# A feed-forward block with adapters: three pieces of work in another order

## The edit

VectorE makes the low part of the first weight piece ahead of the low part of the first x piece, and TensorE takes the products with it in that order. VectorE and ScalarE do `t_part(0)` ahead of `b_part(0)` (VectorE) and `b_part(1)` (ScalarE), and TensorE runs one more product of the short tile ahead of `adapters(0)` and `adapters(1)`. In tile 4 VectorE adds the first gate's sum ahead of the split of tile 5's weights (`quarters`).

```diff
--- before.py
+++ after.py
@@ -512,8 +512,8 @@
             for i in range(2):
                 a_part(i)
             b_part(0)
+            t_part(0)
             b_part(1)
-            t_part(0)
             w_part(2)
             silu_part(0)
             silu_part(1)
@@ -768,16 +768,18 @@
 
             dve.wait_ge(first_landed[0], 16)
             nc.vector.tensor_copy(w_hi[0][:, 0, :, :], w_raw[0][:, 0, :, :]).then_inc(w0_hied, 1)
-            for k in range(KT):
-                x_part(0, k)
-                if k:
-                    dve.wait_ge(w_hied, k)
-                else:
-                    dve.wait_ge(w0_hied, 1)
+            def first_part(k):
                 nc.vector.tensor_tensor(w_lo[0][:, k, :, :], w_raw[0][:, k, :, :], w_hi[0][:, k, :, :].bitcast(F32),
                                         SUB).then_inc(w_loed, 1)
-                if k == 0:
-                    number_rows()
+
+            dve.wait_ge(w0_hied, 1)
+            first_part(0)
+            x_part(0, 0)
+            number_rows()
+            for k in range(1, KT):
+                x_part(0, k)
+                dve.wait_ge(w_hied, k)
+                first_part(k)
             dve.wait_ge(mask_made, 3)
             nc.vector.tensor_copy(mask[2 * Q:P, :], mask[0:2 * Q, :]).then_inc(mask_made, 1)
             for k in range(KT):
@@ -789,9 +791,9 @@
             b11, b12, b21, b22 = x_sum_raw[1], x_sum_raw[3], x_sum_raw[4], x_sum_raw[2]
             nc.vector.tensor_tensor(b11, b12, b11, SUB).then_inc(xs_made, 1)
             nc.vector.tensor_tensor(b12, b22, b12, SUB).then_inc(xs_made, 1)
-            b_part(0)
             dve.wait_ge(mask_made, 4)
             t_part(0)
+            b_part(0)
             b_part(1)
             up_part(0)
             w_part(2)
@@ -870,10 +872,12 @@
                     add_sum(j - 1, 1)
                     act_sum(j - 1, 0)
                     times_up(j - 1, 1)
-                if j + 1 < FT:
+                if SUMS < j < FM:
                     quarters(j + 1)
                 add_sum(j, 0)
-                if j > SUMS:
+                if j == SUMS:
+                    quarters(j + 1)
+                else:
                     act_sum(j - 1, 1)
                 if j + 2 < FT:
                     b_part(j + 2)
@@ -1037,11 +1041,15 @@
                         pe.wait_ge(w0_hied, 1)
                     for g, ps in enumerate(banks):
                         mm(ps[:, :], w_hi[0][:, k, g, :], xt_hi[:, k, cols_of(h)], start=k == 0, stop=False)
+                    if k == 0:
+                        pe.wait_ge(w_loed, 1)
+                        for g, ps in enumerate(banks):
+                            mm(ps[:, :], w_lo[0][:, 0, g, :], xt_hi[:, 0, cols_of(h)], start=False, stop=False)
                     pe.wait_ge(x_loed, h * KT + k + 1)
                     for g, ps in enumerate(banks):
                         mm(ps[:, :], w_hi[0][:, k, g, :], xt_lo[:, k, cols_of(h)], start=False, stop=False)
                     pe.wait_ge(w_loed, k + 1)
-                    if k < KT - 1:
+                    if 0 < k < KT - 1:
                         for g, ps in enumerate(banks):
                             mm(ps[:, :], w_lo[0][:, k, g, :], xt_hi[:, k, cols_of(h)], start=False, stop=False)
                     if h == 1 and k == 1:
@@ -1125,9 +1133,9 @@
             for n in range(3):
                 short_unit(1, 0, n)
             short_unit(1, 1, 0)
+            short_unit(1, 1, 1)
             adapters(0)
             adapters(1)
-            short_unit(1, 1, 1)
             short_unit(1, 1, 2)
             weights(4, 0)
             weights(4, 1)
```

## The program it belongs to

```python
x, idx          # x [8, 128, 512]; idx [8]: which adapter each batch entry uses
def cond(x):    # F = 1376, adapter rank 16, SCALE = 0.5
    def lora_add(base, inp, A, B):
        t = einsum('bri,bni->bnr', A[0][idx], inp)
        return base + einsum('bor,bnr->bno', B[0][idx], t) * SCALE
    gate = lora_add(einsum('bnh,fh->bnf', x, W_gate), x, A_gate, B_gate)
    up   = lora_add(einsum('bnh,fh->bnf', x, W_up),   x, A_up,   B_up)
    act  = silu(gate) * up
    return lora_add(einsum('bnf,hf->bnh', act, W_down), act, A_down, B_down)
w = (weight_q - zero_point) * scale        # groups of 128 inputs
return x + einsum('bsi,oi->bso', cond(x), w) + bias
```

## The kernel as it stood

| | |
|---|---|
| median of 3 runs (lowest to highest) | 226.36 us (224.83 to 228.68) |
| the profiled execution: time, span | 225.09 us, 222.2 us |
| granted TensorE clock over the span | 1.0 of full speed |
| TensorE matmul busy | 218.2 us, 98% of the span |
| VectorE busy, ScalarE busy | 160.4 us (72%), 106.6 us (48%) |
| TensorE waits, all of them | `PE td_ps L1119 <- DVE zeros L746` 1.1 us; `PE up_ps L1161 <- DVE silu L842` 0.2 us |
| chain that ended last, by engine | PE 95%, DVE 3%, ACT 1% |

### Profiler output for the unedited kernel

How to read it: one execution, slowest core, us unless ns; L and a number is a source line. 1 busy time by engine, 2 the same in 40 slices (tenths; PEclk the granted TensorE clock), 3 DMA queues, 4 the chain that set the end, 5 groups by cost and what they waited for, 6 DMA issues and landing times.

```text
span 222.2 us, 2899 instructions
## 1 busy us (share of the span) xinstructions
PE 218.2 (98%) x1076; PEld 185.0 (83%) x1076; DVE 160.4 (72%) x235; ACT 106.6 (48%) x159; POOL 44.9 (20%) x46
## 2 busy tenths in 40 slices
PE   7999999999999999999999999999999999999995
PEld 7889988888878888888888888888888888888884
DVE  3977897999898888888888656766251579308674
ACT  4871876868463737373736353755311534204000
POOL 3287778200000000000000060002994000000000
PEclk9999999999999999999999999999999999999999
DMA  6978557980002011020200081590621100007616
GB/s 206 388 227 248 159 165 200 259 195 5 3 0 65 30 46 52 10 85 5 91 3 0 0 266 44 146 348 3 212 97 56 62 0 0 3 0 208 264 61 222
DMA packets 9276, 24.62 MB, mean 111 GB/s; under 512 B 1520, under 2 KB 2416, under 8 KB 9136
## 3 DMA queue, kind: packets, MB, share of 16 engines
q1 hardware_dynamic: 7216, 18.36, 24.7%
q0 software_dynamic: 1616, 5.83, 9.5%
q10 hardware_dynamic: 432, 0.27, 0.4%
HBM read 22.36 MB, written 2.10 MB: 110 GB/s over the span
## 4 chain that ended last, share of the span: by engine, by line
PE 95%; DVE 3%; ACT 1%; issue 0%; DVEq 0%
PE gate_ps L1155 17%; PE up_ps L1155 15%; PE up_ps L1224 12%; PE gate_ps L1224 12%; PE gate_ps L1086 5%; PE up_ps L1086 4%; PE td_ps L1155 3%; PE td_ps L1071 3%; PE td_ps L1112 2%; PE td_ps L1110 2%; PE td_ps L1119 2%; PE up_ps L1161 2%; PE gate_ps L1161 2%; PE gate_ps L1274 1%; PE up_ps L1071 1%; PE gate_ps L1071 1%
## 5 line engine op out<-in xcount | busy, mean ns | idle before, releaser
L394 POOL DMA_INDIRECT wl_raw<-in_b_dn,rows x4 | 3.9, 966 | 88.5 <-PE up_ps L1161 87.5
L696 DVE SCALAR_TENSOR_TENSOR b_stack<-b_hi,lo_rows,b_raw 96x1024 fp32r<-96x1024 f32 x11 | 14.0, 1276 | 2.7 <-ACT b_hi L463 2.7
L574 ACT CAST act_hi<-silu 128x512 fp32r<-128x512 f32 x7 | 4.3, 620 | 22.1 <-DVE silu L857 22.1
L463 ACT CAST b_hi<-b_raw 96x1024 fp32r<-96x1024 f32 x11 | 11.5, 1046 | 6.1 <-DMA b_raw<-in_b_early,rows 4.7
L743 DVE TENSOR_TENSOR wd_lo<-wd_raw,wd_hi 128x1280 fp32r<-128x1280 f32 x4 | 6.5, 1623 | 8.0 <-ACT wd_hi L497 8.0
L1224 PE MATMUL up_ps<-act_hi,wd_hi 128*128 128x512 f32 x40 | 9.8, 392 | 0.0
L1224 PE MATMUL gate_ps<-act_hi,wd_hi 128*128 128x512 f32 x40 | 9.8, 390 | 0.0
L1224 PE MATMUL up_ps<-act_lo,wd_hi 128*128 128x512 f32 x40 | 9.7, 389 | 0.0
L1224 PE MATMUL gate_ps<-act_lo,wd_hi 128*128 128x512 f32 x40 | 9.7, 389 | 0.0
L673 DVE TENSOR_TENSOR q_lo<-q_raw,q_hi 128x768 fp32r<-128x768 f32 x7 | 6.7, 956 | 3.3 <-ACT q_hi L447 3.3
L1224 PEld LDWEIGHTS up_ps<-act_lo,wd_hi 128*128 128x128 f32 x40 | 7.5, 188 | 1.6
(11 more groups left out here) (322 smaller groups left out, 646.4 us busy)
## 6 DMA issues: line engine op xcount, KB each, us to landing
q_raw<-in_w_sum SPq DMA_DIRECT2D x7, 512.0 KB, 3.4
wd_raw<-in_w_dn SPq DMA_DIRECT2D x4, 640.0 KB, 4.0
x_raw<-in_x_t SPq DMA_DIRECT2D x8, 256.0 KB, 4.0
zs_in<-in_zs SPq DMA_DIRECT2D x4, 512.0 KB, 5.1
res<-in_x_t SPq DMA_DIRECT2D x8, 256.0 KB, 5.0
out_y<-res SPq DMA_DIRECT2D x7, 256.0 KB, 2.1
w_raw<-in_w_gu SPq DMA_DIRECT2D x3, 512.0 KB, 5.7
wq_int<-in_wq SPq DMA_DIRECT2D x1, 1024.0 KB, 4.8
```

The costliest lines, as they stand in the source:

```text
L394: nc.gpsimd.indirect_dma_start(out=dst, out_offset=None, in_=table, in_offset=bass.IndirectOffsetOnAxis(ap=at_row, axis=0)).then_inc(lande ...
L463: nc.scalar.copy(b_hi[0:KL], b_raw[0:KL, :, j, :]).then_inc(b_hied, 1)
L696: nc.vector.scalar_tensor_tensor(out=b_stack[0:KL, :, j, :], in0=b_hi[0:KL].bitcast(F32), scalar=lo_rows[0:KL, 0:1], in1=b_raw[0:KL, :, j, :],
```

## A guess before measuring

The prediction took TensorE, busy 98% of the span, as the bound. First adapters 0.9, tile 2's 0.1 and tile 4 0.4 summed to 1.4 us over the kernel before: 227.4 us, range 225.5 to 229.0.

## On the chip

Change in run time: +0.63%.

The changed kernel took 226.59 us (median of 12 runs, 225.92 to 227.13), the kernel before 225.07 us (median of 12, 224.41 to 228.68): a ratio of 1.0063, 95% interval 1.0044 to 1.0083. By the ratio it is slower by about 1.4 us, well inside 2%; the two medians lie 1.5 us apart. The three runs of before that the prediction knew had a median of 226.36, which was 1.3 us above the median of the twelve.

What follows compares the result with a forecast made beforehand.

Steps and rivals of the forecast that it cites:

- the first adapters: adapters(0) and adapters(1): B's tile 1 stacked only at 29.2, so adapters(1), wanted at 28.4, starts at 29.25; 0.9 us lost.
- tile 2's: Adapters of tile 2: B's tile 2 follows late by the same chain and may cost another 0.1 us.
- Tile 4: First gate's sum ahead of weight splits removes a 0.2 to 0.3 us wait, but third copy ends later; net 0.4 slower.
- The start: First weight piece's low part and x split are both done before TensorE wants either, so swapping them moves nothing.
- Nothing behind the loss gives it back: After the losses: nothing behind shows slack that would give them back, as TensorE is dense to the end.
- the other side: First adapters, unprofiled runs: B's gather lands later, old order holds t back, new one repairs it; then about 225.6 us.

## Review

### Why the prediction was right, and where it missed

The prediction was: slower by 1.4 us, 227.4 us, between 225.5 and 229.0. Measured were a ratio of 1.0063 (1.0044 to 1.0083), which is 1.4 us, and 226.59 us. The main cause is that t, the adapters' inner result, now goes ahead of B, their outer weights, on VectorE, while B's tiles pass one at a time through a single cast buffer: TensorE reaches its second adapter and stands 0.85 us for B's tile 1. The second cause lies in tile 4, where a copy that TensorE needs is held up on ScalarE. By steps:

- **TensorE is 98% busy and idles 1.1 us at the start and 0.2 us in tile 4, so a change of order gains tenths at most and loses whatever it makes TensorE wait.** Right. Busy time is the same in both profiles (218.2 and 218.1 us); the span grew by 1.7 us, and new waits of 0.85 and 0.67 us, with the slow restarts behind them, are most of it. The Trainium skill says in "PSUM — Partial Sum Buffer", Engine vs sequencer instructions, that the queues of ScalarE and VectorE are strictly first in, first out. The traces agree, as both waits go back to an item that stood behind another in one of these lists: B's tile 0 had been cast at 21.6 but was stacked at 25.45, behind t, and the third copy, which could start as soon as TensorE's product was done when it stood first, ran at 67.42, behind a cast.
- **The main cause: the first adapters, forecast 0.9 us.** Right in mechanism. With t ahead of B on VectorE, the stack of B's tile 0 runs at 25.45 instead of 21.69; the cast of tile 1 shares its buffer and so waits for it (26.82, after 1.05 us of idle ScalarE); the stack of tile 1 ends at 29.2, and TensorE, which is done with all before it at 28.4, stands 0.85 us. When B's tile 1 got a cast buffer of its own and nothing else was changed, that wait vanished, the median span fell from 223.8 to 222.85 us, and the ratio to the kernel before from 1.0063 to 1.0012 (0.9987 to 1.0037). With the adapters' part put back entirely the ratio was 0.9995 (0.9971 to 1.0020).
- **Its size in the trace** was a little larger: by TensorE's lag the first adapters cost 1.08 us (0.9 forecast) and tile 2's 0.20 (0.1 forecast). The forecast put 6.63 us between the first product after t (22.62) and the second adapter (29.25); it took 6.77 (22.47 to 29.24). The rest is the restart: the first two pairs behind the wait start 0.31 us apart instead of 0.24.
- **Tile 4, forecast 0.4 us slower.** Right in mechanism, somewhat too small. The wait for the first gate's sum went (0.34 us gained), but tile 5's splits end later, ScalarE's cast of the sums with them, and the third copy stands behind that cast: TensorE waited 0.67 us. At the product behind the copy the net loss was 0.39, as forecast; the restart behind it, which the forecast left out, made it 0.55. With the splits put back alone the median span was 0.65 us less than the changed kernel's; with the third copy moved ahead of the cast and the splits left where the change puts them, it was 1.05 less and TensorE waited nowhere in tile 4.
- **The start, forecast nothing.** Right: with the start's part alone the ratio was 1.0000 (0.9978 to 1.0022).
- **Nothing behind the loss gives it back.** Right: the lag is 1.71 us at 70 us and 1.7 at the end.
- **What was wrong: the base.** A forecast of 227.4 with a loss of 1.4 puts the kernel before at 226.0. It leaned on three runs with a median of 226.36; twelve gave 225.07. The loss was sized right and the absolute time was 0.8 too high for that reason.
- **What was underrated: the other side.** The prediction named, as the way to be wrong, that B's gather lands later in other executions, that the old order then holds t back, and that the new one repairs this. The first half does happen: with the old order, a stack of B that began at 22.03 pushed t's masks to 23.35 and TensorE waited 0.34 us. The repair is only partial: ScalarE still casts B's tile 0 ahead of t, so a cast of B at 22.50 held t's cast back by 0.3 us and the wait for B's tile 1 grew from 0.85 to 1.17. Against the trace of the kernel before, the old order lost 0, 0.41 and 0.62 us between the first product after t and tile 4, the new one with one buffer 1.27 to 1.60. So the net cost depends on the execution: the adapters' part alone cost 0.6 us by the median spans (ratio 1.0026, 1.0001 to 1.0052), while putting it back in the changed kernel gained 1.1. Why these two differ by 0.5 us was not settled.

### What to carry to other kernels

Before moving an item ahead of another in an engine's list, follow the one moved back: see which buffer it frees, who waits for that buffer, and what stands behind them on the other engine. Here the move in tile 4 removed a wait of 0.2 us on the item moved ahead, and the move at the first adapters one that a single trace of three shows (0.3 us, for t). Both lost more on the item moved back, one by a single cast buffer shared by two engines and one by a copy queued behind a cast on another engine. When TensorE is 98% busy, compare the new end times of its operands with the times at which it wants them, and time the kernel before more than three times before giving an absolute number.

### What the runs showed of the hardware

- TensorE's first 512-column matmuls started 0.43 us apart, later ones 0.23 us. A factor of 1.9 is near that between its two levels, 1.2 and 2.4 GHz, yet the profile's granted clock reads 1.00 in the stretch from 6 to 7 us in all eight traces, also where the matmuls were still 0.43 us apart. That the first matmuls ran at the lower level is therefore read from the distances, not from the clock row. The step came at 5.3 us in the changed kernel's profile, at about 5.6, 6.5 and 7.1 in three others, behind the same warm-up matmuls, and moved TensorE's second weight piece by 0.9 us (6.47 in the changed kernel against 7.36 in the kernel before). The Trainium skill, "TensorE: Matmul & The Clock Gate", What's actually happening, says that the number of slow matmuls varies from run to run of one kernel; the traces agree as far as they go, as two kernels with the same start stepped at 5.3 and 7.1.
- That lead hardly reaches the end. When the fast level came by 5.3 us, TensorE stood 0.2 to 0.5 us for the gathered A instead.
- A wait costs more than the length that the profile lists. The listed idle time begins at the modelled end of the last matmul, 0.40 us behind its start, where the next one was due after 0.23. In the changed kernel's tile 4 the matmul that was due at 67.21 started at 68.05, 0.84 us late for a listed wait of 0.67. And the first matmuls behind it come further apart: two pairs of 512 columns started 0.58 us apart (68.05 and 68.63) where streaming pairs take 0.46. Together that is 0.96 us.
